# A separate semaphore token for the broadcast of B in a selective-scan layer

**Trace summary.** How to read it: one execution, slowest core, us unless ns; L and a number is a source line. 1 busy time by engine, 2 the same in 40 slices (tenths; PEclk the granted TensorE clock), 3 DMA queues, 4 the chain that set the end, 5 groups by cost and what they waited for, 6 DMA issues and landing times.

```text
span 8047.9 us, 43622 instructions; the slowest of 8 cores (7923.6 to 8047.9 us)
## 1 busy us (share of the span) xinstructions
PE 3881.0 (48%) x16512; PEld 2044.7 (25%) x16512; DVE 4787.0 (59%) x1408; ACT 1401.0 (17%) x1270; POOL 265.4 (3%) x276
## 2 busy tenths in 40 slices
PE   2888242342233320435353353534545385868777
PEld 2767232232122210112121121211211132323232
DVE  0211076697679787979798798988943322222222
ACT  0111032332233231212112121221200000000000
POOL 0000010000000000000000000000000000000000
PEclk9978676676666655667676676766777697977788
DMA  6433877776766742030212303022021286757575
GB/s 94 117 102 113 130 111 112 115 101 99 115 108 94 116 85 37 25 68 0 68 15 53 68 0 68 11 57 68 0 68 63 53 126 120 120 117 114 111 122 102
DMA packets 461899, 657.56 MB, mean 82 GB/s; under 512 B 32958, under 2 KB 344382, under 8 KB 442702
## 3 DMA queue, kind: packets, MB, share of 16 engines
q0 software_dynamic: 387344, 402.34, 32.2%
q1 hardware_dynamic: 74350, 252.43, 13.1%
HBM read 829.92 MB, written 134.87 MB: 120 GB/s over the span
## 4 chain that ended last, share of the span: by engine, by line
DVE 55%; PE 17%; DMA 16%; another core or an unknown queue 8%; issue 2%; ACT 1%; DVEq 0%; POOLq 0%; ACTq 0%; SPq 0%; POOL 0%
DVE h_b L121 28%; DVE dBu L121 14%; DMA wr<-WrT 9%; DVE y_acc L121 8%; PE PP L1016 6%; PE PP L415 2%; PE PP L470 2%; PE PP L430 1%; PE PP L839 1%; DVE u_b L121 1%; DMA Cb_b<-W_dt 1%; DVE stat L121 1%; PE PP L726 1%; PE PP L282 1%
## 5 line engine op out<-in xcount | busy, mean ns | idle before, releaser
L121 DVE TENSOR_TENSOR_SCAN h_b<-dAb,dBu 128x4112 f32<-128x4112 f32 x256 | 2233.7, 8725 | 88.6 <-ACT dBu L121 61.5
L726 PE MATMUL PP<-y_acc,sid 128*128 128x512 f32 x2048 | 1192.7, 748 | 1797.5 <-DVE y_acc L121 1797.5
L566 PE MATMUL PP<-y_acc,Cb_b 128*128 128x256 bf16 x4096 | 675.5, 337 | 1422.7 <-DMA Cb_b<-W_dt 862.6
L121 DVE TENSOR_TENSOR dBu<-du_b,Bb_b 128x4096 f32<-128x4096 f32 x256 | 1132.9, 4425 | 27.4 <-DVE h_b L121 0.9
L726 PEld LDWEIGHTS PP<-y_acc,sid 128*128 128x128 f32 x2048 | 487.2, 246 | 2502.5 <-issue 2502.5
L121 ACT ACTIVATE dAb<-d_b,A_bc 128x4096 f32<-128x4096 f32 x256 | 950.6, 3713 | 805.1 <-DMA Bb_b<-bc_hbm 782.0
L1016 PE MATMUL PP<-ue,wr 128*128 128x512 bf16 x4096 | 980.3, 405 | 204.8 <-DMA wr<-WrT 156.9
L566 PEld LDWEIGHTS PP<-y_acc,Cb_b 128*128 128x128 bf16 x4096 | 483.4, 120 | 1591.3 <-issue 1450.8
L1016 PEld LDWEIGHTS PP<-ue,wr 128*128 128x128 bf16 x4096 | 418.2, 103 | 768.3 <-issue 448.4
L121 DVE TENSOR_TENSOR y_acc<-h_b,Cb_b 128x4096 f32<-128x4096 f32 x128 | 566.5, 4426 | 13.3
L121 ACT ACTIVATE carry<-h_b 128x16 f32<-128x16 f32 x256 | 58.6, 229 | 2765.6 <-DVE h_b L121 2765.6
(11 more groups left out here) (106 smaller groups left out, 2019.0 us busy)
## 6 DMA issues: line engine op xcount, KB each, us to landing
Cb_b<-W_dt POOLq DMA_DIRECT2D x128, 1024.0 KB, 11.7
wr<-WrT POOLq DMA_DIRECT2D x64, 2048.0 KB, 15.3
u_sp<-u_b SPq DMA_DIRECT2D x20, 2048.0 KB, 7.0
d_sp<-sres_b POOLq DMA_DIRECT2D x16, 2048.0 KB, 10.0
d_b<-d_sp SPq DMA_DIRECT2D x16, 2048.0 KB, 11.0
Bb_b<-bc_hbm SPq DMA_DIRECT2D x16, 2048.0 KB, 67.5
du_b<-u_sp POOLq DMA_DIRECT2D x16, 2048.0 KB, 43.6
u_b<-u_sp SPq DMA_DIRECT2D x12, 2048.0 KB, 34.9
```

Source lines behind the costliest of these rows:

```text
L121: inst = fn(*a, **k)
L566: cT.inc(te.matmul(pb[bb][:, 0:TA], slab[:, kt * 256 + i * 128: kt * 256 + (i + 1) * 128], xib2[:, kt * TA:(kt + 1) * TA], start=(kt == 0) ...
L726: cT.inc(te.matmul(PP[:, zb * 512:(zb + 1) * 512], sid128[:], y_acc[:, zb * 512:(zb + 1) * 512], start=(n == 0), stop=(n == NST - 1)), 1 i ...
```

**Starting point.**

| | us |
|---|---|
| median of 2 runs | 8092.45 |
| lowest and highest | 8079.63, 8105.28 |
| the profiled execution | 8049.45 |
| span of its slowest core (core 1) | 8047.9 |
| VectorE busy | 4787.0 (59%) |
| TensorE busy | 3881.0 (48%) |
| ScalarE busy | 1401.0 (17%) |
| scans `h_b`, 256 | 2233.7 (8.725 each) |
| products `dBu`, 256 | 1132.9 (4.425 each) |
| VectorE in the chain that ended last | 55% |

**Task.**

```python
delta = jax.nn.softplus(xi @ W_dt + b_dt)          # d, one value per channel and time
A = -jnp.exp(A_log)                                # 16 states
def step(h, inp):
    u_i, d_i, B_i, C_i = inp
    dA = jnp.exp(d_i[:, None, :] * A[None, :, None])
    h = h * dA + d_i[:, None, :] * B_i[:, :, None] * u_i[:, None, :]
    y_i = jnp.sum(h * C_i[:, :, None], axis=1)
    return (h, y_i)
```

**Change tried.** The load of B gets a set of semaphores of its own. VectorE's and ScalarE's wait at the start of a chunk covers d alone (and u on VectorE); VectorE waits for B right before the first `dBu` of the chunk. The order in which the transfers are issued, and what each of them waits for, stays the same.

```diff
+    rBb = Rot(es, nc, "rBb")
+    ROTS = [rA, rB, rSl, rY, rC, rDu, rBb]
...
         def bchain(eng, buf, r0, win):
-            rB.dma(eng,
+            rBb.begin()
+            rBb.dma(eng,
...
         rB.dma(syE, out=d_b[:], in_=d_sp[0])
+        ev_next = rB.tok()
         bchain(syE, Bb_b, 0, 0)
-        ev_next = rB.tok()
+        bb_next = rBb.tok()
...
             du_cur = du_next
+            bb_cur = bb_next
...
             ve.wait_ge(*ev_cur)
...
                 bview = Bbc[:, n * TA:(n + 1) * TA].rearrange(
                     "p (o t) -> p o t", o=1).broadcast_to([128, CT, TA])
+                if n == 0:
+                    ve.wait_ge(*bb_cur)
                 cV.inc(ve.tensor_tensor(dBu3[:, :, 1:TAp], du3, bview, ALU.mult))
...
                         bchain(syE, Bb_b, 0, ch + 1)
+                        bb_next = rBb.tok()
```

More of the change, by code:

```diff
@@ L205, in build_nc @@
     rDu = Rot(es, nc, "rDu")
-    ROTS = [rA, rB, rSl, rY, rC, rDu]
+    rBb = Rot(es, nc, "rBb")
+    ROTS = [rA, rB, rSl, rY, rC, rDu, rBb]
     blk = es.enter_context(nc.Block())
@@ L511, in bchain @@
         def bchain(eng, buf, r0, win):
-            rB.dma(eng,
-                   out=buf[:].rearrange("p (n t) -> p n t", n=NST),
-                   in_=bc_hbm[r0:r0 + NST, win * TA:(win + 1) * TA][None]
-                   .broadcast_to([128, NST, TA]))
+            rBb.begin()
+            rBb.dma(eng,
+                    out=buf[:].rearrange("p (n t) -> p n t", n=NST),
+                    in_=bc_hbm[r0:r0 + NST, win * TA:(win + 1) * TA][None]
+                    .broadcast_to([128, NST, TA]))
         g_b = sbB("g_b", [128, CT * TA], BF16)
```

**Effect.** Faster: a run takes 0.89% less time than it did.

The changed kernel took 8011.57 us (median of 43 runs, 7926.84 to 8134.49), the kernel before 8082.54 us (median of 42 runs, 7998.01 to 8155.4). The ratio is 0.9911 with a 95% interval of 0.9891 to 0.9931: 0.9% faster, or 71 us by the medians (56 to 88 us by the interval). Single executions of one kernel differ by more than the change is worth, so that two single profiles can't show its size; their timelines show where it comes from.

The account below looks back on a forecast made before the run. VectorE was taken to set the time, idling at each chunk's start until B's broadcast lands. 15 x 4.53 = 68 us off 8092, with under 1 us added for semaphores and waits, gave 8027 us, range 7990 to 8080 us.

Parts of the forecast that it names:

- Main cause: At each chunk boundary, du = d·u no longer stands behind B's landing; gives back 4.53 us, 15 x 4.53 = 68 us.
- The forecast time of 8027 us: Whole kernel: predicted time after the change, from 8092 us before, with 0.96 chance of staying within 2%.
- the wait only moves from the multiplication to the first product: VectorE at chunk starts: the wait, 780.0 us over 16 chunks, was said only to move from du to dBu.
- VectorE's time ahead of B is free: VectorE at chunk starts: the 4.42 us multiplication was said to fit into idle time before B lands.
- u lands well before B: Loads at chunk starts: by median landings u needs 43.6 us and B 67.5 us, so u lands some 24 us ahead.
- a milder variant of the prediction: Later chunks: u may land as late as B, those boundaries give nothing, half the gain stays, about 8058 us.
- ScalarE's earlier start is worth nothing: ScalarE at chunk starts: its first exponential moves ahead too, but already ran beside VectorE, so it gains nothing.
- The strongest way to the other side: Chunk boundaries: SBUF work stretches B's landing by a tenth, 6.8 us on each of 15, losing 102 us; about 8126 us.
- Chunk 0 gives nothing: First chunk: no gain, because its scan waits another 61.5 us for ScalarE.

**Why the prediction was right.**

**Main cause: right, and the size too.** The gain is the multiplication du = d·u, 4.42 us long and 4.53 us from start to start, which no longer stands between the landing of the broadcast of B and the first product that reads it. At the start of 15 of the 16 chunks it now runs in time in which VectorE is idle anyway. The sum was 15 x 4.53 = 68 us; measured were 71 us (8082.54 to 8011.57 us, ratio 0.9911, interval 0.9891 to 0.9931), and in the traces the time from B's landing to the first product fell by 69.0 us over the 15 boundaries, alike on all 8 cores. With ScalarE alone held back until B was there and VectorE as changed, the kernel took 8013.68 us (0.9921 of before), the whole gain. With VectorE alone held back it took 8105.28 us (1.0018), nothing.

**The forecast time of 8027 us: 15 us too high, for reasons beside the mechanism.** It started from 8092 us, the median of two runs, where 42 runs give 8082.54; and 8092 less the 68 us is 8024, not 8027.

**That the wait only moves from the multiplication to the first product: not so as put.** VectorE is idle at a boundary until B lands, and the multiplication now fills 4.5 us of that, so the idle time shrinks by what the kernel gains. VectorE's waits for u and B fell from 777.2 to 691.2 us (means over 8 cores): 68 us of it by this work, 13 us because B landed earlier in that execution, and about 5 us at chunk 0, which came back as a longer wait for ScalarE. The forecast sum didn't use the sentence.

**That VectorE's time ahead of B is free: right, shown by more of it.** Three more multiplications of the same size ahead of the wait left the time at 8003.15 us (0.9896 of before); the same three behind the wait made it 8238.83 us (1.0203), 236 us more by the medians and 204 us more than the changed kernel by the traces' time from B's landing to the first product.

**That u lands well before B: right.** It was read from medians over 16 chunks (43.6 and 67.5 us), which don't say that it holds on each chunk, and a milder variant of the prediction feared that half of the boundaries would give nothing. In the changed kernel all 16 first products waited for B on every core, 351.7 us in total on the slowest; the shortest of these waits at the 15 boundaries was 4.5 us, the longest 44.2 us. At the last boundaries (two on the slowest core, up to seven on others) the end of the old chunk's work, not u, holds the multiplication. The timeline of the last boundary of the changed kernel (core 7):

```profile
5505.02 0.37 SPq L97 DMA_DIRECT2D Bb_b<-bc_hbm  x1
...
5528.54 9.23 DVE L121 SCALAR_TENSOR_TENSOR y_acc<-u_b,Dp_c,PP 128x256 f32<-128x256 f32 x16 [10.23 <-PE PP L733]
5537.88 4.42 DVE L121 TENSOR_TENSOR g_b<-y_acc,sres_b 128x4096 bf16<-128x4096 f32 x1
...
5542.41 4.42 DVE L121 TENSOR_TENSOR du_b<-d_b,du_b 128x4096 f32<-128x4096 f32 x1
...
5559.57 4.43 DVE L121 TENSOR_TENSOR dBu<-du_b,Bb_b 128x4096 f32<-128x4096 f32 x1 [12.74 <-DMA Bb_b<-bc_hbm]
```

There the multiplication follows the old chunk's last work without a gap, and 12.74 us of idle time are still left behind it.

**That ScalarE's earlier start is worth nothing: right, but by a thin margin.** Behind B its exponential and copy end 4.07 us after the product's start, and the scan starts at 4.53 us. By these rows an exponential 0.5 us longer would have made ScalarE's half of the change needed too; no run tried it.

**The strongest way to the other side, that work in SBUF stretches B's transfer: didn't happen.** A tenth of the landing time was feared, 6.8 us per boundary. The median landing was 67.5 us before and after on the slowest cores. With 18 us of VectorE work ahead of B it was 69.3 us there, within what it differs by between executions, and the kernel was not slower; a stretch of under 1 us per boundary isn't excluded. The Trainium skill, SBUF — State Buffer, section Terms, says that engines and DMA reach SBUF by separate ports and can't conflict there. The runs agree within that bound.

**Chunk 0 gives nothing: right.** Its first scan waited for ScalarE for 61.5 us before and 65.5 us after; what VectorE gained ahead of it turned into that wait.

**What stays open:** the intervals of the times leave 56 to 88 us for the gain, so by them a second, smaller effect of some 15 us either way isn't excluded; in the traces nothing but the landings of B, which differ between executions of any kernel, stands beside the 69.0 us. Why those landings differ by up to 48 us in sum isn't known. The three products ahead of B were expected to cost 10 to 25 us, since the free time of 5 to 45 us per boundary is shorter than 13.6 us on some. They cost 2 to 18 us by core, and 8.5 us on the slowest, where B landed late and one boundary alone was too short; that is too little to show in the time.

**What to carry to other kernels.**

One wait for several transfers makes everything wait for the slowest. Give each transfer a semaphore of its own where its first reader differs, and put each wait right before the first instruction that reads the data. What that is worth is the work between the old and the new place of the wait, times the boundaries at which the late transfer still ends last. The idle time shrinks by this work and by no more: here it was 68 us of some 780 us of waiting, and the 67.5 us that B's transfer takes stay as they are. Check that the early data are there soon enough on each boundary, and look for an engine whose own first step fits beside the reader: its half of the change is worth nothing.

**What the runs showed of the hardware that was not expected.**

The same transfer of u lands in two quite different times on different cores of one execution. The landing times on core 0 and on core 1 of the kernel before (us from issue to landing, the median in the middle; for the tile `du_b`, 16 loads of u and 2 later ones of another tensor):

```profile
DMA to landing us min/median/max: 13.3/26.4/40.3
```

```profile
DMA to landing us min/median/max: 12.9/41.0/47.9
```

In that execution four cores had medians of 26 to 27 us and four of 40 to 44 us, and B followed it less strongly (61.5 us on core 0, 67.5 us on core 1). In the changed kernel five cores were at 25 to 29 us and three at 37 to 44 us. In every kernel's profile the slowest core had a late u, and which cores these were changed with the execution.

The cores go in pairs: 0 and 1, 2 and 3, 4 and 5, 6 and 7. In each of the 24 pairs of the six profiled executions, the core that reaches the scan stage later (by 8 to 17 us) is the one with the later u, the later B and the longer span. In the kernel before, B's 15 landings add up to 904.9 us on core 0 and 950.3 us on core 1, and the spans are 7997.9 and 8047.9 us; so most of the 50 us between them is B's, on which VectorE waits. In all 44 executions of the changed kernel on record, the spans of the two cores of every pair lie 32 to 73 us apart. Why the later core of a pair gets its data later isn't known from these runs.
